# Cross-attention and feed-forward in fp32: a tile of x normalised a slot later, and wo's split and the mask's bias in other slots of GpSimd

## The diff under test

The first two steps of the normalisation, and the last, move one slot on; the slots of the variance and of the sum with b_out stay. GpSimd splits wo in slot 7 in place of slot 1, and makes the mask's bias in slots 13 and 11 in place of 12 and 2. The raw weights use two buffers by turns; wo now shares one with wq, and wv with wk. The loads are issued in another order, and wait for the splits that free their buffers.

```diff
-X_STATS, X_MEAN, X_VAR, X_ADD, X_NORM = 0, 1, 3, 4, 4
+X_STATS, X_MEAN, X_VAR, X_ADD, X_NORM = 1, 2, 3, 4, 5
...
-WEIGHT_SPLITS = {1: ("wo", -1, 0), 2: ("wq", 1, 0), 5: ("wk", 1, 0), 10: ("wv", 1, 0)}
+WEIGHT_SPLITS = {2: ("wq", 1, 0), 5: ("wk", 1, 0), 7: ("wo", -1, 0), 10: ("wv", 1, 0)}
...
-WEIGHTS = ("wq", "wk", "wv", "wo")
+WEIGHTS = ("wq", "wk", "wo", "wv")
...
                 if kind == "wq":
+                    wait_step(sp, split["wo"], at, 2, -2)
+                elif kind == "wk":
                     wait_step(sp, split["wv"], at, 2, 2 * dn)
-                elif kind == "wk":
-                    wait_step(sp, split["wo"], at, 2, 2 * dn - 2)
                 elif kind == "wv":
-                    wait_step(sp, split["wq"], at, 2, 2 * dn + 2)
+                    wait_step(sp, split["wk"], at, 2, 2 * dn + 2)
+                elif valid(at, 1):
+                    wait_step(sp, split["wq"], at, 2, 4)
                 else:
-                    if valid(at, 1):
-                        wait_step(sp, split["wk"], at, 2, 4)
-                    else:
-                        wait_step(sp, split["wo"], at, 2, 0)
+                    wait_step(sp, split["wo"], at, 2, -2)
...
                 double_weights(at, "wq")
+                load_weights(at, "wo", -1)
+                double_weights(at, "wk")
                 load_weights(at, "wv", 1)
-                double_weights(at, "wk")
                 store_tile_of_y(at)
...
                 double_queries(at, 1, 0)
-                load_weights(at, "wo", 0)
                 double_weights(at, "wv")
...
-                    if s == 12 and q == QUADS - 1 and valid(at, 1):
+                    if s == 13 and q == QUADS - 1 and valid(at, 1):
...
-                    if s == 2 and q == 0 and valid(at, 0):
+                    if s == 11 and q == 0 and valid(at, 0):
```

## The computation

```python
# x (8, 512, 256), ctx (8, 1024, 256), 16 heads of 64, all float32
def xattn(x, ctx, mask, Wq, Wkv, Wout, b_out):
    q = heads(x @ Wq.T)
    k, v = split(ctx @ Wkv.T)            # heads(k), heads(v)
    sim = einsum('bhid,bhjd->bhij', q, k) * 64 ** -0.5
    attn = softmax(where(mask, sim, -max_float))
    return merge(einsum('bhij,bhjd->bhid', attn, v)) @ Wout.T + b_out

def ffn(x):                              # ternary weights w1, w2
    h = gelu(layer_norm(x) @ ternary(w1).T + b1)
    return layer_norm(h) @ ternary(w2).T + b2

x = x + xattn(layernorm(x), ctx, mask, ...)
x = x + ffn(layernorm(x))
```

## Baseline

| what | before |
|---|---|
| median of 3 runs | 2031.41 us (2030.7 to 2034.4) |
| profiled execution: its time, its span | 2024.74 us, 2022.9 us |
| mean granted clock of TensorE | 0.982 |
| TensorE busy | 1895.6 us (94%) |
| GpSimd busy | 1507.0 us (74%) |
| VectorE busy | 1457.4 us (72%) |
| ScalarE busy | 1416.3 us (70%) |

### Profiler output for the unedited kernel

How to read it: one execution, slowest core, us unless ns; L and a number is a source line. 1 busy time by engine, 2 the same in 40 slices (tenths; PEclk the granted TensorE clock), 3 DMA queues, 4 the chain that set the end, 5 groups by cost and what they waited for, 6 DMA issues and landing times. The chain is left out here.

```text
span 2022.9 us, 58925 instructions
## 1 busy us (share of the span) xinstructions
PE 1895.6 (94%) x23772; PEld 1424.9 (70%) x23772; DVE 1457.4 (72%) x2966; ACT 1416.3 (70%) x2495; POOL 1507.0 (74%) x1383
## 2 busy tenths in 40 slices
PE   2899999999999999999999999999999999948998
PEld 1677677767777777777777777777777777626887
DVE  4577877777777767676777777777777677738996
ACT  2677777777777777777777777777777777716765
POOL 1677777787777777887777778877777778637885
PEclk7999999999999999999999999999999999978999
DMA  5433334343333433343324343333334333010100
GB/s 157 123 82 78 90 79 103 82 100 79 94 72 93 98 90 96 95 103 82 92 70 106 82 103 82 89 76 95 82 93 100 82 103 75 17 43 32 50 34 32
DMA packets 151589, 168.81 MB, mean 83 GB/s; under 512 B 77814, under 2 KB 100598, under 8 KB 151068
## 3 DMA queue, kind: packets, MB, share of 16 engines
q1 hardware_dynamic: 151276, 164.97, 32.6%
q0 software_dynamic: 48, 0.13, 0.1%
HBM read 63.33 MB, written 17.83 MB: 40 GB/s over the span
## 5 line engine op out<-in xcount | busy, mean ns | idle before, releaser
L611 POOL TENSOR_SCALAR probs<-probs,rinv 128x1024 f32<-128x1024 f32 x512 | 603.6, 1179 | 364.4 <-DVE rinv L920 363.6
L913 DVE CUSTOM_DVE_ANT_0 s_ps<-s_ps,mask_bias 128x1024 f32<-128x1024 f32 x512 | 629.9, 1230 | 139.8 <-PE s_ps L696 129.5
L851 ACT ACTIVATE probs<-s_ps,low 128x1024 f32<-128x1024 f32 x512 | 569.4, 1112 | 23.7 <-DVE low L913 23.7
L711 PE MATMUL m_ps<-pt,v_sb 128*64 128x512 f32 x2048 | 469.3, 600 | 0.9 <-DVE pt L882 0.9
L695 PE MATMUL s_ps<-k_hi,q_both 64*128 64x512 f32 x1024 | 442.0, 432 | 4.8 <-POOL k_lo L616 2.8
L696 PE MATMUL s_ps<-k_hi,q_both 64*128 64x512 f32 x1024 | 442.0, 432 | 0.0
L679 PEld LDWEIGHTS t_ps<-ident,probs 64*128 64x128 f32 x8192 | 314.6, 139 | 155.0 <-issue 143.3
L882 DVE COPY pt<-t_ps 128x512 f32<-128x512 f32 x512 | 349.5, 683 | 92.1 <-PE t_ps L679 84.4
L679 PE MATMUL t_ps<-ident,probs 64*128 64x64 f32 x8192 | 348.3, 224 | 43.7 <-DVE pt L882 39.1
L822 ACT ACTIVATE pt<-t_ps 128x512 f32<-128x512 f32 x512 | 306.1, 598 | 73.1 <-PE m_ps L711 34.1
L711 PEld LDWEIGHTS m_ps<-pt,v_sb 128*64 128x64 f32 x2048 | 135.9, 137 | 261.3 <-issue 260.9
(11 more groups left out here) (139 smaller groups left out, 3935.3 us busy)
## 6 DMA issues: line engine op xcount, KB each, us to landing
q_both<-q_both SPq DMA_DIRECT2D x128, 256.0 KB, 3.8
wq_both<-wq_both SPq DMA_DIRECT2D x64, 256.0 KB, 4.8
wk_both<-wk_both SPq DMA_DIRECT2D x128, 128.0 KB, 3.2
wv_both<-wv_both SPq DMA_DIRECT2D x64, 256.0 KB, 5.1
raw_w<-in_wq SPq DMA_DIRECT2D x32, 256.0 KB, 5.5
raw_w<-in_wk SPq DMA_DIRECT2D x32, 256.0 KB, 2.6
raw_in<-in_ctxT SPq DMA_DIRECT2D x32, 256.0 KB, 4.6
raw_w<-in_wv SPq DMA_DIRECT2D x32, 256.0 KB, 5.6
```

The source lines that it names most:

```text
L611: pool.tensor_scalar(tile, tile, rinv[:, t:t + 1], 1.0, ALU.mult, ALU.mult).then_inc(normed, 1)
L711: last = pe.matmul(out, now[:, g, 2 * j + r], chunk, start=j == 0, stop=j == QT - 1)
L851: act.activation(probs[:, t % (2 * QT)], s_ps[:, t % 2], ACT.Exp, bias=low[:, t:t + 1], scale=-1.0, accum_out=rowsum[:, t:t + 1]).then_inc ...
L913: dve.tensor_tensor_reduce(out=tile, in0=tile, in1=bias, scale=1.0, scalar=LARGEST, op0=ALU.add, op1=ALU.min, accum_out=low[:, s:s + 1]).t ...
```

## A guess before measuring

TensorE was taken to bound the attention steps, losing 37.4 us in transposes waiting for VectorE to empty t_ps. The terms summed as 9 + 2 + 10 - 4 = 17 us gained, giving 2014 us, range 2005 to 2030.

## Measured

Run time went down by 1.4%.

The kernel after takes 2003.16 us, median of 4 runs (2002.55 to 2003.49); the kernel before, timed beside it, 2031.06 us (2029.38 to 2034.4). The ratio is 0.986, with a 95% interval of 0.9846 to 0.9875: 28 us less.

What follows compares the result with a forecast made beforehand.

Steps and rivals of the forecast that it cites:

- the batches' first steps: Slot 1 work makes x_rstd late, VectorE waits before x_n, TensorE loses 1.13 us; moving it gains 8 x 1.13 = 9 us.
- the small waits of other steps: TensorE's small waits for VectorE in steps other than a batch's first; the change regains perhaps 2 us.
- the last steps' slot 6: q_both rest ends some 2.4 us sooner, context loads land in time; 1.4 us back in each of 7 steps, 10 us.
- two new costs: x_n ending just as TensorE wants it, 2 us in all; wv loading only after wk's split, 2 us at the start.
- slot 2 of the last steps: In a batch's last step, the wait on xn_lo in slot 2 stays; no gain counted.
- the 37.4 us of waits: TensorE's transposes waiting for VectorE to empty t_ps, 33 waits; the change is worth whatever part it takes away.
- The 56 us: Attention step of sixteen slots: with nothing holding it up, TensorE is busy for nearly all of its 56 us.
- The strongest way to the other side: x_n, ahead of the masking, late by 0.8 us in 32 steps: 26 us lost against 17, 2040 us; slower 0.10.

## Review

### Why the prediction was right in its direction and wrong in its size

A step of the attention is one batch and one group of four heads; a batch has four steps, and a step 16 slots. x_rstd is the factor that scales a tile of x, x_n the tile so normalised; ctx_lo is the second part of the context split in two, made by VectorE.

**The step that failed.** The prediction forecast 17 us as 9 for the batches' first steps, 2 for the small waits of other steps, 10 for the last steps' slot 6, less 4 for two new costs. It priced lateness by the idle time that TensorE's rows show. Slot 5, where that lateness falls, gave back 17 us over all steps in place of 9 + 2; slot 2 of the last steps, put at nothing, gave 2.6 us; and the 4 us of costs were not seen where they had been put. These three are 13 us too low together. The 10 us of slot 6 came out between 2.5 and 11 us, by which execution of the kernel before it is measured against.

**The cause.** The gain comes from taking wo's split, 1.9 us of GpSimd's time, out of slot 1. With wo alone moved, and the tile of x and the mask's bias left where they were, the kernel took 2002.97 us, 0.9857 of the kernel before (0.9831 to 0.9883), against 0.986 (0.9846 to 0.9875) for the whole change. With wo left in its slot, its buffer and its order of loads, but its split cut to a small part, the ratio was 0.9853 (0.9836 to 0.9871); so it is GpSimd's time there, and not the shared buffer or the order of the loads. The mask's bias, to which the prediction gave a part of the lateness, was in its old slot in both runs and cost nothing to be seen. GpSimd does its work in program order, and in slots 1 and 2 it fell behind; VectorE then waited up to 2.25 us for x_rstd in slot 4, and its late masking and its late emptying of the transposes lengthened TensorE's slot 5.

**Moving x_n a slot later was not the remedy.** Done alone it gave 7 us (ratio 0.996, 0.9949 to 0.997). It takes VectorE's wait for x_rstd away, but GpSimd is still late: in the batches' first steps TensorE then waits for GpSimd's products with rinv (slot 5 at 3.52 us, against 4.20 before and 2.67 after), and in seven steps TensorE waits for x_n, which takes up to 2.30 us beside GpSimd's instructions. With wo moved nothing is left for this part to gain: the two ratios lie within each other's intervals. In the trace it costs a little: slot 6 of the last steps is 6.67 to 6.71 us in all seven after the whole change, and 5.57 or 5.58 us in four of seven with wo alone moved. The prediction gave both parts one common sum and did not tell which carried it.

**The term of the first steps was too small.** The prediction took 1.13 us for each batch's first step, the idle time that TensorE's row shows, and made 9 us of it. The slot was 1.53 us longer than it need be, 11 us over the eight (the attention's first step gained only 0.7 us).

**The small waits of the other steps were too small by more.** The prediction gave them 2 us. Slot 5 was 0.31, 0.30 and 0.14 us too long in the second, third and last steps, which is 8 x 0.61 + 7 x 0.14 = 6 us. No idle time stood in the third step's rows, for a record of a matmul is longer than the distance to the next one. TensorE's timeline of a third step before:

```profile
608.18 0.41 PE L641 MATMUL m_ps<-wv_both,ctx_hi 64*128 64x256 f32 x4
608.41 0.29 PE L641 MATMUL m_ps<-wv_both,ctx_lo 64*128 64x256 f32 x2
608.80 0.71 PE L679 MATMUL t_ps<-ident,probs 64*128 64x64 f32 x16
```

and after:

```profile
600.17 0.41 PE L640 MATMUL m_ps<-wv_both,ctx_hi 64*128 64x256 f32 x4
600.41 0.29 PE L640 MATMUL m_ps<-wv_both,ctx_lo 64*128 64x256 f32 x2
600.53 0.66 PE L678 MATMUL t_ps<-ident,probs 64*128 64x64 f32 x16
```

The last group starts 0.39 us behind the one above it in the first and 0.12 us in the second; the 0.29 us of the matmul's record hide most of that pause. In slot 5 of the first steps 0.4 us are missing in the same way (1.13 us on record, 1.53 us of length). In slots 2, 6 and 10 of the last steps hardly anything is: slot 6 stood 1.74 us on record and was 1.8 us longer than in the other steps. So the 37.4 us of waits, which the prediction took as all that could be won, leave out nearly all the small waits of slot 5 and a quarter of those in the first steps. The 56 us that the prediction gave a step which nothing holds up are those of a batch's last step, waits included: the other three take 52.3 us each after the change, and took 53.9, 52.7 and 52.7 us before.

**The context tiles of the last steps: the loads came sooner, and a part of that was lost again.** The prediction had GpSimd's q_both rest end, and so the loads start, 2.4 us sooner, with 1.4 us back in slot 6 of each last step, 10 us. The rest ended 1.8 us sooner, the loads were issued 1.8 us sooner in five of seven steps and up to 2.8 us in the others, but slot 6 went only from 7.15 to 6.67 us, 2.5 us in seven batches by the one trace (by a second trace of the kernel before, in which slots 6 and 7 were longer, 11 us; see the range). What the forecast left out is that the two ctx_lo then meet GpSimd's instructions at another point. After the change, in the step looked at, they take 3.23 us for two: the first begins 0.1 us into one of GpSimd's products and ends 0.54 us behind it, the second does the same with k_lo. In the same step before, GpSimd worked beside them too, but they began when only 0.35 and 0.33 us of its instructions were left, and took 0.90 and 0.89 us. With GpSimd's work there cut short, each takes 0.7 us, slot 6 is 5.38 us, and the kernel took 1994.65 us (ratio 0.9817, 0.979 to 0.9845): the 8 us between that and the kernel after are what GpSimd's work in those slots still costs. The Trainium skill, page "SBUF — State Buffer", section "Who interferes with whom", states that a VectorE instruction with two SBUF inputs contends with a GpSimd instruction that reads SBUF. The trace agrees: 3.23 us beside GpSimd's work, 0.68 and 0.69 us with that work cut short.

**Slot 2 of the last steps** was to stay, and gained 0.38 us in each, 2.6 us in all. VectorE there makes the second part of the normalised x, and ends it 0.54 to 0.55 us behind the GpSimd instruction that it runs beside: before the change wo's second operation, after it the first of wq's split, which ends 0.37 us earlier in the step. With wo's split cut short in its old slot, that operation of wq ended 0.5 us later than after the change, and the slot was 6.23 us, no shorter than before.

**The costs that were feared**, 2 us for x_n ending late and 2 us for wv's later load, were not seen: no step waits for x_n after but the one at the start, which waits as long before (15.1 and 14.9 us), and the attention's first scores start at 58.9 us after and 59.6 us before.

**The range.** By the traces the attention is 22.8 us shorter where 17 were forecast, which alone would have made 2008 us, inside the range. The times gave 28 us, and 2003.16 us lies 2 us under the range. The trace before was of an execution of 2024.74 us, faster than all timed ones (2029 to 2034 us). A second trace of the kernel before, of a run of 2037.04 us, was longer by 8.3 us in slots 6 and 7 of the last steps, where the context tiles landed later and ctx_lo was longer. After the change slot 6 is 6.67 to 6.71 us and slot 7 2.67 to 2.68 us in all seven last steps of the trace, and the four times lie within 1 us. The run that moved only the tile of x, with wo's split still in slot 1, has the long slots too (slot 6 up to 8.39 us, slot 7 4.16 and 4.20 us in two steps); in none of the traces with wo's split moved or cut is slot 7 above 2.68 us. So the change also took away a spread that the one trace did not show. How much of the 28 us it makes in the timed runs is not known.

The strongest way to the other side, x_n standing in front of the masking and costing 0.8 us in each step, did not come about with GpSimd on time: slot 5 is 2.67 us in every kind of step.

### What to carry to other kernels

An engine that works in program order and is far from busy (GpSimd at 74%) can still set the pace where its work bunches up in a few slots: look at which slot its results are late in, and move the job that nobody awaits out of it. A pause of TensorE that is shorter than the record of one matmul leaves no idle time in the profile, so measure the distance between starts from slot to slot and compare it with that of a slot at rest. And before counting on an earlier transfer, look at what the work that it releases will run beside, and at which point of the other engine's instruction it will begin.

### What the runs showed of the hardware that had not been expected

x_n, the same VectorE operation on 128 x 256 fp32, took 0.40 us (median) with wo alone moved, 1.15 us in most steps before and 2.17 us where, with the tile of x alone moved, it stood through the rest of GpSimd's k_lo and the two instructions behind it: a factor of five for one instruction, by what GpSimd did at that moment. The excess follows from GpSimd's end: the 1.15 us ended 0.15 us behind the GpSimd product in which they had begun, and a ctx_lo that GpSimd held up 0.54 to 0.55 us behind. It goes the other way too: GpSimd's k_lo took 1.29 us (median) and 1.70 us beside ctx_lo, and a product that ctx_lo went ahead of took 1.66 us in place of 1.12.
